# Row transform in halves, and idle matmuls of ones at the end of the weight phase, in a fused Fourier layer and 3x3 convolution

## The chip, the cores and the metric

The kernel runs on the 8 cores of one Trainium2 chip. Each core computes one of the 8 images by itself, and nothing passes between cores. The metric is the device time of the slowest core in microseconds.

## What is computed

The input `x` is (8, 256, 256, 64), channels last, float32. Two layers follow each other, each with a residual; `_gn` is a group normalisation over pairs of channels and all pixels.

```python
def _L0_conv_ref(u, w_pos_r, w_pos_i, w_neg_r, w_neg_i):
    u_ft = jnp.fft.rfft2(u, axes=(1, 2))
    top = einsum('bxyi,ioxy->bxyo', u_ft[:, :32, :32, :], w_pos)
    bot = einsum('bxyi,ioxy->bxyo', u_ft[:, h - 32:, :32, :], w_neg)
    # out_ft is zero but for top and bot
    return jnp.fft.irfft2(out_ft, s=(h, w), axes=(1, 2))
x = x + _L0_conv_ref(_gn(x), ...)
x = x + conv3x3(_gn(x), L1_conv_kernels)      # padding 1, 64 -> 64 channels
```

So only 64 row frequencies (kx) and 32 column frequencies (ky) live; each has its own complex 64x64 weight matrix.

## The kernel before, in words

Four parts run one behind the other, each a block of its own with a barrier at its end.

`setup` loads constants and the 3x3 kernels. `phase_a` reads the image and makes the 64x32 modes by dense transforms.

`phase_m` multiplies the modes with their weights. 64 MB of weights arrive in 64 DMAs of 1 MB, two for each ky (`NKY` = 32, `NBK` = 2). `multiply(n)` on TensorE waits for such a DMA and runs one group of four float32 matmuls side by side, each with a 128x32 stationary operand and 512 columns (L588), into banks 4 to 7. VectorE picks the wanted blocks out (L703) and sums them (L706). Every eight ky `turn_modes` brings the result into the layout `oc` (L617, banks 2 and 3 in turn), and ScalarE and VectorE take and square it; `cross_modes` (L603, banks 0 and 1) makes the companion half of `om`. Behind the last group of the last ky come VectorE's pick and sum, then L603, L617 and the barrier.

`phase_b` does all else, and its fill is what the change rearranges. The pieces are:

- `over_kx(d)` (L904), the row transform: a matmul for each channel pair, with the modes `om` as 128x128 stationary operand and the table `eh` of 256 image rows as moving one. A step `d` is four such matmuls into a pair of banks, eight steps in all, over the bank pairs 4, 6 and 2 in turn.
- `take_t(d)`: ScalarE (L1013) and VectorE (L1129) copy the step's result to `th`, two pieces of 64x512 each. ScalarE alone takes all four pieces of step 1.
- `over_ky(h)` (L921), the column transform of 8 image rows: four float32 matmuls with half of the array's rows each, into bank pair 0 and 2 in turn (`y_bank_of`). It waits until `add_pixels` of h - 2 is done; the first one waits for every take.
- `add_pixels(h)` (L1139; `first_parts`, L1146 to L1152, for h = 0 in halves) adds the image and makes the residual `yb`. GpSimd's `parts(h)` (L1228 to L1230) makes Winograd-like sums and differences `vb`; for h = 0 VectorE makes them itself.
- `high(h)` on ScalarE (L1022, L1026) and `low(h)` on VectorE (L1162; `low_first`, L1157) split `vb` scaled by the norm into a high and a low float16 part.
- `product(k, i)` (L949): block k of the 3x3 convolution, four parts i into banks 4 to 7, each of three products (high x high, low x high, high x low). There are 33 blocks (`NBLK`); `plus_minus` (ScalarE, L1036), `join_sums` and `join_sides` (VectorE, L1173, L1183) make the output of a block, and a DMA stores it.
- Between the takes run the scalar steps of the norm: `group_sums` (L888), `variance` (L1086 to L1090), `norm_sum` (L892), `root_sd`, `root_fro`, `scales` (L1100 to L1114), and the scaling of the 3x3 weights: `scaled_weights` (ScalarE, L1001), `centre` (VectorE, L1121), `high_weights` (ScalarE, L1005), then GpSimd's L1234.

Nothing plans the order: each engine does its list as written out, and semaphores hold it. TensorE's list in the fill is over_kx 0 and 1, group_sums, over_kx 2 and 3, norm_sum, over_kx 4 to 7, over_ky 0 to 3; then for each block k two parts of the product, over_ky(k + 4), the other two parts. VectorE's list in the fill ends with the takes, `first_parts(0)` and `(1)`, `add_pixels(1)`, `low_first(0)` and `(1)`, `add_pixels(2)`, `add_pixels(3)`.

Of the kernel before, what the change touches and what calls it, by code (L numbers as in the profile page):

```python
# [35 lines left out]
CW = {}  # L36
# [486 lines left out]
def phase_m(nc, w_all, cst_in, late_consts_in, ps, cst, con, ident, ones, mean0, dev0, room, late, xc, om, oc, terms, stat, w_in):  # L523
# [8 lines left out]
    NBK = KB // KI  # L532
    BANKS, M0, S0 = 4, 4, 2
    NOT = NKY // 8
    STEPS = 8 + (NOT - 1) + 5 + 2

# [9 lines left out]
    with ExitStack() as ctx:  # L546
# [28 lines left out]
        @block.tensor  # L575
        def _(pe):
            def multiply(n):
                pe.wait_ge(s_ready, n + 1)
                for k in range(NBK):
                    g = NBK * n + k  # L580
                    pe.wait_ge(w_in[g % SLOTS], g // SLOTS * 16 + 16)
                    w = weight_slot(room, late, g).rearrange("p (q e) -> p q e", q=TQ)
                    if g >= BANKS:

                        pe.wait_ge(o_evac, g - BANKS + 1)
                    for tq in range(TQ):

                        last = nc.tensor.matmul(ps[32 * tq:32 * tq + KB * NCOL, M0 + g % BANKS, :],  # L588
                                                st[:, n % 2, KB * tq:KB * (tq + 1), :].rearrange("p k n -> p (k n)"),
                                                w[:, tq, :], start=True, stop=True)  # L590
                    last.then_inc(o_done, 1)

            def cross_modes(p):
# [176 lines left out]
def phase_b(nc, x_b, out, late_consts_in, ps, con, halves, taps, w_sq, dev0, om, oc, xc, terms, stat):  # L770
# [22 lines left out]

    CT = 4
    NT = C // 2 // CT
    T_BANKS = (4, 6, 2)
    T_ACT = (1,)
    N_TDVE = NT - len(T_ACT)
    t_bank_of = lambda d: T_BANKS[d % len(T_BANKS)]
    LAST_KY = NKY // 8 - 1  # L800

    CV = 4
    y_bank_of = lambda h: 2 * (h % 2)
    with ExitStack() as ctx:
# [34 lines left out]
        def banks_of(h):  # L839
            return ps[:, y_bank_of(h):y_bank_of(h) + 2, :].rearrange("p b (k w) -> p (b k) w", k=2)  # L840

# [9 lines left out]
        def t_views(d, a, e):  # L851

            src = ps[64 * a:64 * a + 64, t_bank_of(d):t_bank_of(d) + 2, :]
            src = src.rearrange("p b (i m e r) -> p e m r (b i)", i=2, m=NH, e=2)[:, e, :, :, :]
            c = C // 2 * a + CT * d
            return th[64 * e:64 * e + 64, :, :, c:c + CT], src

# [26 lines left out]
        def _(pe):  # L884
# [9 lines left out]
            def over_kx(d):  # L894

                if d == T_BANKS.index(2):
                    pe.wait_ge(oc_even, 1)
                    pe.wait_ge(oc_odd, 1)
                if d >= len(T_BANKS):
                    before = d - len(T_BANKS)  # L900
                    pe.wait_ge(t_act, before + 1)
                    pe.wait_ge(t_dve, before + 1 - sum(i <= before for i in T_ACT))
                for i in range(CT):
                    last = nc.tensor.matmul(ps[:, t_bank_of(d) + i // 2, i % 2 * H:(i % 2 + 1) * H],  # L904
                                            om[:, CT * d + i, :, :, :].rearrange("p a f y -> p (a f y)"), eh, start=True, stop=True)
                last.then_inc(t_done, 1)

            def over_ky(h):

                if h == 0:  # L910
                    pe.wait_ge(squares_done, 1)
                    pe.wait_ge(fro_ready, 1)
                    pe.wait_ge(t_act, NT)
                    pe.wait_ge(t_dve, N_TDVE)
                if h >= 2:

                    pe.wait_ge(y_added, h)
                for k in range(2):
                    for e in range(2):
                        mine = slice(64 * e, 64 * e + 64)  # L920
                        last = nc.tensor.matmul(ps[:, y_bank_of(h) + e, k * W:(k + 1) * W],  # L921
                                                th[mine, h, 2 * k:2 * k + 2, :].rearrange("p r c -> p (r c)"), fi[mine, :],
# [3 lines left out]
            def product(k, i):  # L926

                if i == ORDER[0]:
                    pe.wait_ge(z_lo, min(k, NH - 1) + 2)
                    if k == 0:  # L930
                        pe.wait_ge(wh_made, 1)
                        pe.wait_ge(wl_made, 1)

                if k > 0 and i == 1:
                    pe.wait_ge(pm_made, k)
# [21 lines left out]
            pe.wait_ge(late_consts_in, 16)  # L957
            for d in range(2):
                over_kx(d)
            group_sums()  # L960
            for d in range(2, 4):
                over_kx(d)
            norm_sum()
            for d in range(4, NT):
                over_kx(d)
            for h in range(LEAD):
                over_ky(h)
            for k in range(NBLK):
                for i in ORDER[:2]:
                    product(k, i)  # L970
                if k + LEAD < NH:
                    over_ky(k + LEAD)
                for i in ORDER[2:]:
                    product(k, i)

        @block.scalar
        def _(act):
# [66 lines left out]
            take_t(2)  # L1044
            root_fro()
            take_t(3)
            take_t(4)
            scaled_weights()
            take_t(5)
            high_weights()  # L1050
            take_t(6)
            take_t(7)
            high_first(0)
            high_first(1)
            high(1)
            for k in range(NBLK):
                plus_minus(k)
                if k + 2 < NH:
                    high(k + 2)

        @block.vector
        def _(dve):
# [126 lines left out]
            take_t(0)  # L1189
            variance()  # L1190
            take_t(2)
            frobenius()
            take_t(3)
            scales()
            take_t(4)
            centre()
            for d in range(5, NT):
                take_t(d)
            dve.wait_ge(cleared, 1)
# [68 lines left out]
```

## Time and profile before

| what | us |
|---|---|
| runs of the kernel before | 526.46, 528.01, 545.95 (median 528.01) |
| the profiled execution, its own time | 527.47 |
| its span, slowest core (core 7) | 525.7 |
| spans of the other cores | 522.8 to 524.9 |
| mean granted clock of TensorE, cores | 0.80 to 0.81 |
| TensorE busy / VectorE / ScalarE / GpSimd, core 7 | 418.7 / 416.8 / 174.1 / 221.6 |

The span is from the first to the last instruction of the core. A float32 matmul shows as two MATMUL records, each with its LDWEIGHTS, so counts of records are twice the counts of matmuls. PEclk is the clock granted to TensorE as a share of full speed. In a timeline a group is a run of the same instruction, with its start and busy time, and in brackets how long its engine sat idle before it and what ended that. A row of windows gives the stretch, its length, the busy time and count of PE, PEld, DVE, ACT and POOL, the granted clock, the DMA engines' busy share and GB/s.

### The profile page before, as it was taken

The numbers are of one execution on the slowest core, as the hardware profiler recorded it, in microseconds if no ns is written. First come the engines' busy times: TensorE is split into PE (matmuls) and PEld (weight loads), VectorE is DVE, ScalarE is ACT, GpSimd is POOL, SyncE is SP. The second block draws the span as 40 slices with busy tenths as digits, with TensorE's granted clock in tenths as the row PEclk, the third lists the DMA queues.
The fourth block names the chain that finished last, engine by engine and source line by source line (L and its number), as shares of the span: only waits on it lengthen the run. The fifth ranks groups of instructions, "written<-read, shape, count | busy, mean of one in ns | idle before, by whom it ended". The sixth has DMA issues, their size and how long they took to land. (4 is left out here: it accounts for less than half of the span.)

```text
span 525.7 us, 5637 instructions; the slowest of 8 cores (522.8 to 525.7 us)
## 1 busy us (share of the span) xinstructions
PE 418.7 (80%) x2103; PEld 174.7 (33%) x2103; DVE 416.8 (79%) x512; ACT 174.1 (33%) x188; POOL 221.6 (42%) x103
## 2 busy tenths in 40 slices
PE   0685797566575756676687799999999999999996
PEld 0221353111211201021076344445444444545453
DVE  1687673699999886686658899877877788999995
ACT  0576612100200200020065444533543454555551
POOL 0046500000000000000001799988898888999950
PEclk9999998686776665565588588888888889999999
DMA  8999999999999999999452324433442344552223
GB/s 229 346 337 339 340 339 334 344 342 341 344 340 326 334 347 340 344 342 340 140 140 101 122 99 140 162 138 143 160 150 91 120 160 161 160 161 80 81 80 132
DMA packets 24299, 119.17 MB, mean 227 GB/s; under 512 B 3280, under 2 KB 3664, under 8 KB 11984
## 3 DMA queue, kind: packets, MB, share of 16 engines
q1 hardware_dynamic: 24272, 118.81, 66.5%
q8 instruction: 17, 0.28, 0.2%
q14 instruction: 10, 0.08, 0.1%
HBM read 101.89 MB, written 16.91 MB: 226 GB/s over the span
## 5 line engine op out<-in xcount | busy, mean ns | idle before, releaser
L1234 POOL TENSOR_TENSOR b_wl<-b_wt,b_wh 128x1024 f16<-128x1024 f32 x1 | 2.1, 2127 | 219.3 <-ACT b_wh L1005 219.3
L1162 DVE SCALAR_TENSOR_TENSOR b_zl<-b_vb,b_sc,b_zh 128x2048 f16<-128x2048 f32 x31 | 87.5, 2823 | 2.2 <-ACT b_zh L1022 2.2
L949 PE MATMUL ps<-b_zh,b_wh 128*128 128x512 f16 (+2 forms) x288 | 85.0, 387 | 3.0 <-DVE b_zl L1157 1.9
L949 PE MATMUL ps<-b_zl,b_wh 128*128 128x512 f16 (+2 forms) x288 | 84.8, 387 | 0.0
L949 PE MATMUL ps<-b_zh,b_wl 128*128 128x512 f16 (+2 forms) x288 | 84.7, 386 | 0.0
L1036 ACT ACTIVATE b_pm<-ps,stat,b_sc 128x512 f32<-128x512 f32 (+1 forms) x66 | 47.2, 766 | 110.8 <-PE ps L949 97.7
L588 PE MATMUL ps<-room,cst 128*32 128x512 f32 x256 | 47.1, 848 | 35.0 <-DVE cst L695 21.4
L1228 POOL TENSOR_TENSOR b_vb<-b_yb 128x1024 f32<-128x1024 f32 x31 | 61.6, 1987 | 25.9 <-DVE b_yb L1139 25.6
L1230 POOL TENSOR_TENSOR b_vb<-b_yb 128x512 f32<-128x512 f32 x31 | 72.5, 2338 | 0.0
L588 PE MATMUL ps<-late,cst 128*32 128x512 f32 x256 | 49.7, 886 | 26.2 <-DVE cst L695 9.8
L1022 ACT ACTIVATE b_zh<-b_vb,b_sc 128x2048 f16<-128x2048 f32 x31 | 62.0, 1999 | 12.2 <-POOL b_vb L1230 12.2
L703 DVE TENSOR_TENSOR m_picked<-ps,cst 128x512 f32<-128x512 f32 x64 | 43.4, 700 | 28.2 <-PE ps L588 27.2
L1229 POOL TENSOR_TENSOR b_vb<-b_yb 128x512 f32<-128x512 f32 x31 | 65.1, 2100 | 0.0
L706 DVE TENSOR_REDUCE om<-m_picked 128x64 f32<-128x1024 f32 x32 | 61.5, 1920 | 1.1
L1183 DVE SCALAR_TENSOR_TENSOR b_ob<-ps,b_sc,b_ob 128x1024 f32<-128x1024 f32 (+1 forms) x33 | 41.4, 1256 | 24.5 <-PE ps L949 24.1
L921 PE MATMUL ps<-cst,b_th 64*128 64x256 f32 x256 | 41.8, 453 | 4.6 <-DVE b_yb L1146 1.8
L1173 DVE SCALAR_TENSOR_TENSOR b_ob<-ps,b_sc,b_pm 128x1024 f32<-128x1024 f32 (+1 forms) x33 | 41.2, 1248 | 1.3 <-ACT b_pm L1036 1.3
L353 PE MATMUL ps<-room,cst 128*64 128x512 f32 x128 | 31.9, 631 | 12.7 <-DMA room<-x 9.6
L949 PEld LDWEIGHTS ps<-b_zh,b_wl 128*128 128x128 f16 x288 | 30.1, 105 | 33.8 <-issue 19.6
L949 PEld LDWEIGHTS ps<-b_zl,b_wh 128*128 128x128 f16 x288 | 30.1, 104 | 33.9 <-issue 19.7
L949 PEld LDWEIGHTS ps<-b_zh,b_wh 128*128 128x128 f16 x288 | 27.2, 102 | 41.3 <-issue 25.5
L510 POOL TENSOR_TENSOR late<-late 128x2048 f32<-128x2048 f32 x5 | 22.7, 4550 | 39.8 <-ACT late L397 39.8
(147 smaller groups left out, 377.6 us busy)
## 6 DMA issues: line engine op xcount, KB each, us to landing
room<-w_all SPq DMA_DIRECT2D x32, 1024.0 KB, 12.6
late<-w_all SPq DMA_DIRECT2D x32, 1024.0 KB, 12.5
room<-x SPq DMA_DIRECT2D x16, 1024.0 KB, 18.5
b_xt<-x_b SPq DMA_DIRECT2D x16, 1024.0 KB, 5.7
out<-b_ob SPq DMA_DIRECT2D x32, 512.0 KB, 3.1
cst<-constants SPq DMA_DIRECT2D x1, 680.5 KB, 7.3
kw<-kernels SPq DMA_DIRECT2D x2, 144.0 KB, 7.4
cst<-constants SPq DMA_DIRECT2D x1, 229.5 KB, 12.3
```

What stands on the lines that cost most here:

```text
L588: last = nc.tensor.matmul(ps[32 * tq:32 * tq + KB * NCOL, M0 + g % BANKS, :], st[:, n % 2, KB * tq:KB * (tq + 1), :].rearrange("p k n -> p ...
L703: nc.vector.tensor_tensor(picked[:, n % 2, k, :, :], ps[:, M0 + g % BANKS, :].rearrange("p (i o) -> p i o", i=KI), mask, ALU.mult).then_in ...
L706: nc.vector.tensor_reduce(om[:, :, :, 0, n], picked[:, n % 2, :, :, :].rearrange("p k i (a o) -> p o a (k i)", a=2), AX.X, ALU.add).then_i ...
L921: last = nc.tensor.matmul(ps[:, y_bank_of(h) + e, k * W:(k + 1) * W], th[mine, h, 2 * k:2 * k + 2, :].rearrange("p r c -> p (r c)"), fi[mi ...
L949: last = nc.tensor.matmul(ps[:, CV + i, at * PH:(at + len(pairs)) * PH], w[:, part, 2 * side:2 * side + 2, :].rearrange("p q o -> p (q o)" ...
L1022: nc.scalar.activation(z_slot(zh, h), v_slot(h), ACT.Copy, scale=col["rstd"]).then_inc(z_hi, 1)
L1036: last = nc.scalar.activation(pm[:, side, 0:n], ps[:, CV + 1, 0:n], ACT.Identity, scale=scale, bias=mean)
L1162: v.scalar_tensor_tensor(z_slot(zl, h), v_slot(h), col["rstd"], z_slot(zh, h), ALU.mult, ALU.subtract).then_inc(z_lo, 1)
L1183: v.scalar_tensor_tensor(both, ps[:, CV + 2:CV + 4, 0:n], col["inv_f"], both, ALU.mult, ALU.add).then_inc(out_joined, 1)
L1228: nc.gpsimd.tensor_tensor(vb[:, h % VB, :, 0:2, :], cols[:, :, :, 0:PH], cols[:, :, :, 1:1 + PH], ALU.subtract)
L1229: nc.gpsimd.tensor_tensor(vb[:, h % VB, :, 2, :], even, odd, ALU.add)
L1230: nc.gpsimd.tensor_tensor(vb[:, h % VB, :, 3, :], even, odd, ALU.subtract).then_inc(v_made, 1)
```

## The change

Weight phase: behind each of the last six groups of L588 (ky 29, 30 and 31) TensorE runs two float32 matmuls with `ones` (128x128) as stationary operand and 512 columns of the constants (`fi`, `ident`, `pair_re`) into bank 2, which nobody reads. Ahead of the first one it waits until the squares of the third turned group are made.

Row transform: a step is now eight matmuls of 128 columns (`CT` = 8, `HH` = 128), that is, eight channel pairs for half of the image rows, so steps 0 to 3 make rows 0 to 127 and steps 4 to 7 rows 128 to 255. The column transform's first one waits for steps 0 to 3 alone, the one of h = 16 for the rest. Steps 4 and 5 stand between the first column transforms, steps 6 and 7 in the middle of blocks 2 and 5. ScalarE takes steps 1, 4, 5, 6 and 7 alone, VectorE shares 0, 2 and 3. The column transforms have one bank pair (0 and 1) in place of two, and each waits for `add_pixels` of h - 1.

```diff
@@ phase_m
+    IDLE_BANK, RUNNING_FROM = 2, NKY - 3
+            def keep_running(count):
+                for _ in range(count):
+                    nc.tensor.matmul(ps[:, IDLE_BANK, :], ones[:, :], cst[:, CW["fi"][0]:CW["pair_re"][1]], start=True, stop=True)
...
                     last.then_inc(o_done, 1)
+                    if n >= RUNNING_FROM:
+                        if g == NBK * RUNNING_FROM:
+                            pe.wait_ge(squares_done, NOT - 1)
+                        keep_running(2)
@@ phase_b
-    CT = 4
-    NT = C // 2 // CT
-    T_BANKS = (4, 6, 2)
-    T_ACT = (1,)
+    CT = 8
+    NTH = C // 2 // CT
+    HH = H // 2
+    T_BANKS = (4, 6, 2, 4, 6, 4, 2, 2)
+    T_ACT = (1, 4, 5, 6, 7)
+    T_AT = {2: 6, 5: 7}
+    t_before = lambda d: max((i for i in range(d) if T_BANKS[i] == T_BANKS[d]), default=None)
+    n_dve = lambda d: sum(i not in T_ACT for i in range(d + 1))
-    y_bank_of = lambda h: 2 * (h % 2)
...
+                if t_before(d) is not None:
+                    pe.wait_ge(t_act, t_before(d) + 1)
+                    pe.wait_ge(t_dve, n_dve(t_before(d)))
                 for i in range(CT):
-                    last = nc.tensor.matmul(ps[:, t_bank_of(d) + i // 2, i % 2 * H:(i % 2 + 1) * H],
-                                            om[:, CT * d + i, :, :, :].rearrange("p a f y -> p (a f y)"), eh, start=True, stop=True)
+                    last = nc.tensor.matmul(ps[:, T_BANKS[d] + i // 4, i % 4 * HH:(i % 4 + 1) * HH],
+                                            om[:, CT * (d % NTH) + i, :, :, :].rearrange("p a f y -> p (a f y)"),
+                                            eh[:, d // NTH * HH:(d // NTH + 1) * HH], start=True, stop=True)
@@ over_ky
-                    pe.wait_ge(t_act, NT)
-                    pe.wait_ge(t_dve, N_TDVE)
-                if h >= 2:
-                    pe.wait_ge(y_added, h)
+                if h % (NH // 2) == 0:
+                    d = NTH * (h // (NH // 2) + 1) - 1
+                    pe.wait_ge(t_act, d + 1)
+                    pe.wait_ge(t_dve, n_dve(d))
+                if h >= 1:
+                    pe.wait_ge(y_added, h + 1)
@@ product, then TensorE's list
+                if k == 0 and i == ORDER[0]:
+                    pe.wait_ge(t_act, T_BANKS.index(2, NTH))
...
-            for d in range(2):
-                over_kx(d)
+            over_kx(0)
+            over_kx(1)
             group_sums()
-            for d in range(2, 4):
-                over_kx(d)
+            over_kx(2)
             norm_sum()
-            for d in range(4, NT):
-                over_kx(d)
-            for h in range(LEAD):
-                over_ky(h)
+            over_kx(3)
+            over_ky(0)
+            over_kx(4)
+            over_ky(1)
+            over_kx(5)
+            over_ky(2)
+            over_ky(3)
             for k in range(NBLK):
                 for i in ORDER[:2]:
                     product(k, i)
                 if k + LEAD < NH:
                     over_ky(k + LEAD)
+                if k in T_AT:
+                    over_kx(T_AT[k])
@@ ScalarE's list
             take_t(2)
             root_fro()
+            scaled_weights()
             take_t(3)
+            high_weights()
+            high_first(0)
             take_t(4)
-            scaled_weights()
+            high_first(1)
             take_t(5)
-            high_weights()
-            take_t(6)
-            take_t(7)
-            high_first(0)
-            high_first(1)
             high(1)
             for k in range(NBLK):
...
+                if k in T_AT:
+                    take_t(T_AT[k])
@@ VectorE's list
             take_t(0)
             variance()
+            frobenius()
             take_t(2)
-            frobenius()
+            scales()
+            centre()
             take_t(3)
-            scales()
-            take_t(4)
-            centre()
-            for d in range(5, NT):
-                take_t(d)
```

## Rows read from the trace of the kernel before

**Rows 1.** The page: the 40 slices.

```profile
PEclk9999998686776665565588588888888889999999
```

**Rows 2.** Chain that ended last, core 7: start us, length us, what.

```profile
296.33 4.66 PE ps L949 x12
...
324.10 1.27 PE ps L921 x8
325.37 6.41 PE ps L949 x30
...
476.80 1.06 PE ps L921 x8
477.86 5.30 PE ps L949 x30
```

**Rows 3.** Windows of core 7.

```profile
264.60:268.00 3.40, 3.05 (x35) 2.39 (x35) 0.84 (x4) 1.31 (x4) 0.00 (x0) 0.50 0.00 0
268.00:272.80 4.80, 4.80 (x24) 4.20 (x23) 3.82 (x14) 4.10 (x9) 0.00 (x0) 1.00 0.72 234
272.80:291.90 19.10, 14.95 (x68) 11.88 (x66) 15.09 (x35) 12.14 (x20) 2.13 (x1) 0.81 0.34 107
291.90:302.20 10.30, 7.95 (x26) 3.95 (x28) 8.12 (x6) 3.75 (x4) 9.80 (x6) 0.50 0.47 156
...
380.00:433.00 53.00, 53.00 (x247) 24.45 (x245) 42.44 (x28) 22.97 (x21) 44.42 (x21) 0.81 0.35 129
...
435.50:480.00 44.50, 44.50 (x249) 22.02 (x248) 43.80 (x28) 23.39 (x21) 43.13 (x21) 1.00 0.48 154
```

**Rows 4.** Windows of core 0.

```profile
299.80:433.30 133.50, 133.50 (x608) 60.72 (x605) 110.27 (x71) 58.85 (x52) 117.08 (x56) 0.81 0.36 132
433.70:520.00 86.30, 85.14 (x464) 41.58 (x462) 82.92 (x54) 43.74 (x42) 69.21 (x33) 1.00 0.33 122
```

**Rows 5.** Timeline of PE, 244 to 271: start, busy us, engine, line, form, count, [idle before].

```profile
244.37 1.94 PE L588 MATMUL ps<-late,cst 128*32 128x512 f32 x8 [1.54 <-issue]
...
259.41 1.92 PE L588 MATMUL ps<-late,cst 128*32 128x512 f32 x8 [0.52 <-DMA late<-w_all]
264.06 0.72 PE L603 MATMUL ps<-om,cst 128*128 128x256 f32 x2 [2.72 <-DVE om L706]
264.71 2.01 PE L617 MATMUL ps<-cst,om 128*32 128x128 f32 x32
...
267.07 4.16 PE L904 MATMUL ps<-cst,om 128*128 128x256 f32 x16 [0.35 <-PEq L546]
```

**Rows 6.** Timeline of PE: three full-array f32 groups, at clocks 1.00, 1.00 and 0.81.

```profile
62.03 7.20 PE L364 MATMUL ps<-cst,late 128*128 128x128 f32 x64 [0.82 <-DVE late L477]
70.06 7.41 PE L311 MATMUL ps<-om,cst 128*128 128x512 f32 x16 [0.83 <-ACT a_gh L404]
...
275.34 8.67 PE L904 MATMUL ps<-cst,om 128*128 128x256 f32 x32
```

**Rows 7.** Timeline of ACT in the fill.

```profile
271.27 2.40 ACT L1013 ACTIVATE b_th<-ps 64x512 f32<-64x512 f32 x4 [0.15 <-PE ps L904]
...
278.96 1.15 ACT L1001 ACTIVATE b_wt<-taps,b_sc 128x1024 f32<-128x1024 f32 x1
```

**Rows 8.** Timeline of DVE in the fill.

```profile
270.27 1.40 DVE L1129 COPY b_th<-ps 64x512 f32<-64x512 f32 x2
...
271.96 0.16 DVE L1089 SCALAR_TENSOR_TENSOR b_sc<-b_sc 128x1 f32<-128x1 f32 x1
...
280.15 0.71 DVE L1121 SCALAR_TENSOR_TENSOR b_wt<-cst,b_sc,b_wt 64x128 f32<-64x128 f32 x2 [0.32 <-ACT b_wt L1001]
...
289.04 0.68 DVE L1146 TENSOR_TENSOR b_yb<-ps,b_xt 128x512 f32<-128x512 f32 x1
...
292.17 4.11 DVE L1157 SCALAR_TENSOR_TENSOR b_zl<-b_vb,b_sc,b_zh 128x1024 f16<-128x1024 f32 x2
```

**Rows 9.** Timeline of PE in the fill.

```profile
285.59 2.39 PE L921 MATMUL ps<-cst,b_th 64*128 64x256 f32 x16 [1.58 <-DVE b_th L1129]
```

More of the change, by code:

```diff
@@ L792, in phase_b @@
     LEAD = 4
-    CT = 4
-    NT = C // 2 // CT
-    T_BANKS = (4, 6, 2)
-    T_ACT = (1,)
-    N_TDVE = NT - len(T_ACT)
-    t_bank_of = lambda d: T_BANKS[d % len(T_BANKS)]
+    CT = 8
[6 more added lines that the diff above has]
+    n_dve = lambda d: sum(i not in T_ACT for i in range(d + 1))
     LAST_KY = NKY // 8 - 1
     CV = 4
-    y_bank_of = lambda h: 2 * (h % 2)
     with ExitStack() as ctx:
@@ L839, in banks_of @@
         def banks_of(h):
-            return ps[:, y_bank_of(h):y_bank_of(h) + 2, :].rearrange("p b (k w) -> p (b k) w", k=2)
+            return ps[:, 0:2, :].rearrange("p b (k w) -> p (b k) w", k=2)
         def z_slot(t, h, rows=slice(0, RP)):
@@ L851, in t_views @@
         def t_views(d, a, e):
[L853 to L856, printed above, removed]
+            src = ps[64 * a:64 * a + 64, T_BANKS[d]:T_BANKS[d] + 2, :]
+            src = src.rearrange("p b (i m e r) -> p e m r (b i)", i=CT // 2, m=NH // 2, e=2)[:, e, :, :, :]
+            c = C // 2 * a + CT * (d % NTH)
+            m = NH // 2 * (d // NTH)
+            return th[64 * e:64 * e + 64, m:m + NH // 2, :, c:c + CT], src
         @block.sync
@@ L898, in over_kx @@
                     pe.wait_ge(oc_odd, 1)
[L899 to L902, printed above, removed]
+                if t_before(d) is not None:
+                    pe.wait_ge(t_act, t_before(d) + 1)
+                    pe.wait_ge(t_dve, n_dve(t_before(d)))
                 for i in range(CT):
-                    last = nc.tensor.matmul(ps[:, t_bank_of(d) + i // 2, i % 2 * H:(i % 2 + 1) * H],
-                                            om[:, CT * d + i, :, :, :].rearrange("p a f y -> p (a f y)"), eh, start=True, stop=True)
+                    last = nc.tensor.matmul(ps[:, T_BANKS[d] + i // 4, i % 4 * HH:(i % 4 + 1) * HH],
+                                            om[:, CT * (d % NTH) + i, :, :, :].rearrange("p a f y -> p (a f y)"),
+                                            eh[:, d // NTH * HH:(d // NTH + 1) * HH], start=True, stop=True)
                 last.then_inc(t_done, 1)
@@ L920, in over_ky @@
                         mine = slice(64 * e, 64 * e + 64)
-                        last = nc.tensor.matmul(ps[:, y_bank_of(h) + e, k * W:(k + 1) * W],
+                        last = nc.tensor.matmul(ps[:, e, k * W:(k + 1) * W],
                                                 th[mine, h, 2 * k:2 * k + 2, :].rearrange("p r c -> p (r c)"), fi[mine, :],
```

## The prediction

> **What bounds the kernel now.** I read the page's slices first [rows 1]: the clock granted to TensorE (PE) is full for six slices, wavers between 5 and 8 until the twenty-third (about 300 us), stays at 8 until about 434 us and is full after it. The chain that ended last says the same [rows 2]: from 302 us it is nothing but the image convolution (L949) and the column transform (L921), one block after another, 1.27 + 6.41 = 7.68 us a block at first and 1.06 + 5.30 = 6.36 us late. So from the first product at 296.33 [rows 2] every microsecond that PE gets more or less to do is a microsecond of the end, and a change earlier counts by how much it moves that first product. The windows of the clock [rows 3, 4] give the reason for the two block lengths: granted 0.81 (the 2.4 GHz level, cut) from 272.8 us, 1.00 (2.4 GHz) from 435.5 us on core 7; on core 0 the change is at 433.5. Before 302.2 lies a stretch of 0.50 (1.2 GHz), 291.9 to 302.2, after the pauses of the fill. Ahead of all that, the weight phase is bound by the weights' arrival: PE does a group of four matmuls in 1.9 us and waits for the next DMA; the last six groups start from 244.37 to 259.41, 3.0 us apart [rows 5].
>
> **The change part by part.** All is set against the profiled execution: span 525.7, its time 527.5, so 1.8 us lie around the span; the median of the three runs, 528.0, is 0.5 above it.
>
> *A. Idle matmuls (L588's loop).* Twelve f32 matmuls of 512 columns with a 128x128 operand, two behind each of the last six groups. The nearest row is L311, 128x512 f32: 16 records in 7.41 us, less a tail of some 0.4, is 0.43 us a record at clock 1.00 [rows 6]. A matmul is two records, so a pair costs 1.7 us at 1.00 and 3.4 us at 0.50. The groups cost 1.93 us a piece at 0.50 [rows 5], about 1.7 of streaming, 0.85 at 1.00. At 0.50 a round is 1.7 + 3.4 = 5.1 us against 3.0 between arrivals, so PE falls behind until the clock rises. PE at work almost without a pause from 264.06 had 1.00 at 268, and at work from 296.33 had 0.81 at 302.2 [rows 2, 3, 5]. So I put the rise 4 to 6 us behind 244.37: 249.5. By hand: group 1 244.4 to 246.1, pair to 249.5, then rounds of 0.85 + 1.7 plus 0.1 to 0.3 for the two turns between the column-tiled and the full operand (L603's two records of 256 columns stream some 0.45 at 1.00, half of L311's, and L617 follows 0.65 behind its start [rows 5]: at most 0.2 a turn), the small cross matmul 0.4 once. The sixth group ends at 261.2 to 262.4, against 261.33 now. I take 0.3 us later. Behind it come DVE's pick and sum, for which L603 waits until 264.06, then L603 and L617; the last pair of idle matmuls is over before that and costs nothing. L617's 2.01 us ran at 0.50 [rows 3, 5]; at 1.00 its streaming halves, 0.85 less. Sum of A: +0.3 - 0.85 = -0.6 (ends: -1.3 and +2). The Trainium skill speaks against this part (TensorEngine Tiling (Array Packing), Key Properties): changing the tiling mode drains TensorE. The trace agrees in kind, with the up to 0.2 us between L603 and L617; without the rule A would be 0.3 better.
>
> *B. Row transform in halves (L904), fill.* Same multiplications: 64 matmuls of 128 columns in place of 32 of 256, and 128 weight loads in place of 64. Now 32 records take 8.67 us, 0.27 each [rows 6]. Does a 128-column record wait for its weight load? The transposes L364 load 128x128 f32 and stream 128 columns, 64 records in 7.20 us, 0.11 each at 1.00 [rows 6], so load hides there; at 0.81 that is 0.134. A step of eight matmuls is then 16 x 0.134 = 2.1 us, as long as a step of four before (8 x 0.27). If load and stream ran one behind the other it would be 4.3; I take 2.1, the nearest row. What changes is the order. Start of the phase is T (267.07 now, 266.5 after A). Times behind T, with ACT's takes at 0.6 a piece (2.40 for four [rows 7]), DVE's at 0.7 (1.40 for two) and DVE's scalar operations at 0.16 to 0.2 [rows 8]: steps 0 and 1 to 3.6; DVE comes to its first take at 3.2 as now (270.27), has taken 0 at 4.6, the variance (four operations) at 5.2; step 2 and the norm's sum to 6.2; ACT takes 1 (four pieces) 4.0 to 6.4, root, takes 2 to 7.8, root to 8.0; DVE's scales (ten operations in five dependent steps) to 9.5; ACT scales the weights 1.15 [rows 7] to 10.7; DVE centres 0.7 [rows 8] to 11.5 and only then takes 3, to 12.9. The first column transform starts at T + 13.1 where it now starts at T + 18.5 (285.59 [rows 9]): 5.4 us won. But not kept. From that start U: its result after 1.4, DVE's second half-add ends 4.1 behind U (285.59 to 289.04 + 0.68 [rows 8, 9]); PE puts step 4 into that gap (2.1 to 3.4 us), column transform 1 at U + 4.2 to 4.8, step 5, transform 2. Transform 3 now has banks 0 and 1 alone and waits for add_pixels(2), and that stands in DVE's queue behind both low_first (4.11 us [rows 8]): add_pixels(1) to U + 7.4, low_first to 11.5, add_pixels(2) to 12.7, transform 3 to 14.1, and the first product, which is queued behind it on PE, at U + 14.1 = T + 27.3 (26.7 to 28.1). Now it is T + 29.3. Sum of B: -1.9 (ends -2.6 and +0.5; if loads don't hide, steps 4 and 5 bring it to +2).
>
> *C. Clock in block 0.* Now block 0 starts with 5.9 us at 0.50 (296.33 to 302.2), worth some 2.3 us against 0.81. After the change PE pauses about 4.7 us before transform 0 and 3.4 us before transform 3, so the fall to 0.50 stays likely, but the dense stretch starts 1.4 us ahead of the product. -0.5 (0 to -2.3).
>
> *D. Steps 6 and 7 in blocks 2 and 5.* They lie in the stretch where PE never waits, at 0.81: 2 x 2.1 = +4.3 us, all on the path (3.5 at 1.00; 8.6 if loads don't hide). Their takes go to ACT, 2.4 us more in a block of 7.7; of 380 to 433 ACT was busy 22.97 us, DVE 42.44 and PE all 53.00 [rows 3], so ACT has the room and PE has none. The one bank pair for the column transforms I cost at nothing in the loop: the wait now asks for the add that DVE ends in the block before, and DVE has a fifth of its time free at 0.81. At 1.00 it is busy 43.80 of 44.50 [rows 3], so that cover is thin there; were it gone, a block would be DVE's, some 0.1 longer, +1.3 over the last 13.
>
> *E. End of the 0.81 stretch.* On core 7 it ends 162.7 us behind its start (272.8 to 435.5 [rows 3]), and on core 0 at 433.5 [rows 4], while PE is fully busy. If its length is kept and the row transform starts it 0.6 to 1.3 us earlier, the end comes that much earlier: worth 17% of that, -0.2.
>
> Sum: -0.6 - 1.9 - 0.5 + 4.3 - 0.2 = +1.1, span 526.8, time 528.6. What tail and fill win, 3.2 us with C and E, is paid back by 4.3 in the loop. Own range of this case: 525.5 to 532.
>
> **Rivals.**
> *R1, the cut comes earlier.* The 0.81 stretch began at 272.8, after full-array f32 work (L904) had run at 1.00 from 268 [rows 3]. If the idle matmuls, full-array f32 too, bring it on near 252, it ends near 414: the 20 us until 434 run blocks of 6.4 instead of 7.7, -3.3 us; the weights' tail at 0.81 gives +1.2 back. Time 526.5. Against it: one operand is all ones, and half of the other is an identity and a mask. The Trainium skill (TensorE: Matmul & The Clock Gate, Part 1) says of this peak-current cut that operands of all ones don't trip it, and that it holds while the load lasts; the second part this trace does not bear out (PE 100% busy across the release), the first no run here shows, and by it R1 falls.
> *R2, slower: PE stays at 0.50 beneath the idle matmuls.* Place: the six rounds from 244.37. If the rise needs another kind of work, each round is 5.1 to 5.3 us: the sixth group ends near 272.8 instead of 261.3, +11.5 us, and everything behind it moves. It decides if the clock isn't up by about 251; at 255 it costs some 3. Time 540. For it: 0.50 is what the phase had from 244 on. Against: L904's dense f32 raised it.
> *R3, PE doesn't go cold in the fill*, since steps 4 and 5 fill the gaps: block 0 and the transforms at 0.81, 2 us more won. Time 526.5.
> *R4, the cut comes late.* The row transform is now spread between waits; if its stretch at 1.00 doesn't trip it but the loop's steps do, the full 162 us fall on the loop instead of 131: 30 x 17% = +5. Time 533.5.
> *R5, no cut at all.* The loop ran 85 us at 1.00 without one [rows 3, 4]; if nothing trips it, 131 us become 108. Time 506.
> *R6, loads don't hide* (the change doesn't do what halves promise): D 8.6, B +2: time 536.5.
>
> **How the numbers follow.** Main case 0.52, R1 0.13, R3 0.13, R4 0.07, R2 0.05, R5 0.05, R6 0.05. The predicted time is the main case's, 528.6. The range 523.5 to 534.0 takes in R1, R3 and R4 and leaves R2, R5 and R6 out. Faster by over 2% (about what a measurement of this kernel tells from no change) is R5 and a little of other kinds: 0.07; slower by over 2% R2 and half of R6: 0.07; within 2%: 0.86.
>
> **What would show it.** Right: in the weights' tail PE without gaps and a clock of 1.00 before 255; L617 about 1.1 us long; the first column transform near 279.6 and the first product near 294, with a wait of transform 3 on L1139; 16 records of L904 in 2.1 us in two blocks; a release near 432 to 435. Wrong: the last L588 group later than 263; a first product earlier than 291 or later than 297; L904 records 0.2 us or more apart; a 0.81 stretch that begins elsewhere than 268 to 273.

## The result, and the profile after

| | kernel before | kernel after |
|---|---|---|
| runs (us) | 526.46, 526.78, 528.01, 545.95 | 530.07, 530.09, 530.51, 531.23 |
| median | 527.4 | 530.3 |
| profiled execution: its time, span | 527.47, 525.7 (core 7) | 531.23, 529.3 (core 2) |

The ratio is 1.006, with an interval of 1.003 to 1.009: slower by some 3 us, where +1.1 was forecast (528.6 us). Disturbed executions, such as the one of 545.95, are left out of it.

The first thing to read is the spans and granted clocks of the cores, because they no longer agree with each other:

```profile
core 0: 503.3 us, clock 0.859
...
core 2: 529.3 us, clock 0.809
...
core 4: 505.6 us, clock 0.865
...
core 6: 526.9 us, clock 0.826
...
```

The second core of each pair is within 3 us of its neighbour. Four cores end some 20 us ahead of the others. Before, all eight ended between 522.8 and 525.7. The windows of the two kinds, core 2 and then core 0, show why (the column behind the five engines is the granted clock):

```profile
238.00:249.30 11.30, 8.73 (x28) 1.61 (x20) 6.81 (x11) 0.00 (x0) 0.00 (x0) 0.50 1.01 336
249.30:262.60 13.30, 13.30 (x60) 3.89 (x59) 7.33 (x9) 0.39 (x1) 0.00 (x0) 1.00 0.49 170
262.60:273.30 10.70, 9.55 (x92) 7.73 (x89) 7.23 (x19) 5.45 (x12) 0.00 (x0) 1.00 0.44 137
273.30:280.10 6.80, 2.60 (x20) 2.38 (x18) 4.27 (x18) 5.16 (x10) 0.00 (x0) 0.81 0.87 249
280.10:286.90 6.80, 6.12 (x26) 5.16 (x28) 4.42 (x9) 1.97 (x3) 2.12 (x1) 0.50 0.00 0
...
293.70:300.50 6.80, 6.04 (x19) 2.83 (x20) 4.62 (x3) 3.45 (x3) 6.80 (x5) 0.50 0.29 82
300.50:435.10 134.60, 134.60 (x625) 64.01 (x624) 101.64 (x69) 61.16 (x59) 108.70 (x55) 0.81 0.37 131
435.10:527.00 91.90, 89.61 (x486) 43.39 (x484) 87.61 (x57) 46.07 (x44) 72.75 (x34) 1.00 0.36 122
```

```profile
246.60:262.60 16.00, 15.31 (x63) 4.55 (x62) 9.84 (x11) 0.38 (x1) 0.00 (x0) 1.00 0.48 160
262.60:276.90 14.30, 9.80 (x102) 9.08 (x102) 8.41 (x35) 10.01 (x20) 0.00 (x0) 0.98 0.59 221
...
290.50:297.30 6.80, 6.06 (x20) 2.74 (x20) 4.62 (x3) 3.45 (x3) 6.80 (x5) 0.53 0.22 67
297.30:501.00 203.70, 200.96 (x1110) 100.24 (x1108) 196.30 (x125) 107.14 (x102) 185.37 (x88) 1.00 0.39 141
```

Core 2 is cut to 0.81 at 273.3, in the row transform, and released 162 us later at 435.1 (with two spells of 0.50 in between), just as core 7 was before [rows 3]. Core 0 is not cut behind 250 us, and its loop runs at 1.00 from end to end. Earlier in the kernel it had been at 0.81 too (25.1 to 95.5 us, for one), as core 2 had, so it is only the second cut that it escapes. The metric is the slowest core, so the four free cores bring nothing. The account of the sum below compares cut cores with cut cores.

PE's timeline on core 2 is the counterpart of [rows 5, 9] (line numbers have moved: the groups L588 are L594, the idle matmuls L581, L603 is L613, L617 is L627, row transform L915, column transform L935, product L966):

```profile
244.06 1.94 PE L594 MATMUL ps<-late,cst 128*32 128x512 f32 x8 [1.69 <-issue]
245.93 3.66 PE L581 MATMUL ps<-cst,ones 128*128 128x512 f32 x4
249.52 1.07 PE L594 MATMUL ps<-late,cst 128*32 128x512 f32 x8
250.51 1.98 PE L581 MATMUL ps<-cst,ones 128*128 128x512 f32 x4
...
258.68 1.07 PE L594 MATMUL ps<-late,cst 128*32 128x512 f32 x8
259.68 1.99 PE L581 MATMUL ps<-cst,ones 128*128 128x512 f32 x4
261.59 1.07 PE L594 MATMUL ps<-late,cst 128*32 128x512 f32 x8
262.58 1.98 PE L581 MATMUL ps<-cst,ones 128*128 128x512 f32 x4
265.39 0.70 PE L613 MATMUL ps<-om,cst 128*128 128x256 f32 x2 [0.82 <-DVE om L716]
266.02 1.30 PE L627 MATMUL ps<-cst,om 128*32 128x128 f32 x32
267.65 3.81 PE L915 MATMUL ps<-cst,om 128*128 128x128 f32 x32 [0.33 <-PEq L547]
...
271.44 2.05 PE L915 MATMUL ps<-cst,om 128*128 128x128 f32 x16
...
273.49 2.40 PE L915 MATMUL ps<-cst,om 128*128 128x128 f32 x16
280.78 2.08 PE L935 MATMUL ps<-cst,b_th 64*128 64x256 f32 x8 [4.88 <-DVE b_th L1150]
282.79 3.78 PE L915 MATMUL ps<-cst,om 128*128 128x128 f32 x16
...
294.46 2.08 PE L935 MATMUL ps<-cst,b_th 64*128 64x256 f32 x8 [2.86 <-DVE b_yb L1160]
296.47 0.93 PE L966 MATMUL ps<-b_zh,b_wh 128*128 128x512 f16 x2
```

Read it from the top: in the weights' tail PE no longer pauses from 244 on, the clock rises to 1.00 at 249.3, and then a group and its pair of idle matmuls take 2.91 us (258.68 to 261.59). The one long pause of the fill is still 4.88 us, now ahead of the first column transform at 280.78. That transform and step 4 behind it, and later transform 3, run at 0.50. The first product is at 296.47, where it was before at 296.33 [rows 2].

From the first product to the end the chain that ended last decides, on core 2 (start, length, what):

```profile
315.92 1.27 PE ps L935 x8
317.19 2.35 PE ps L915 x16
319.54 6.30 PE ps L966 x24
325.84 1.27 PE ps L935 x8
...
341.20 1.27 PE ps L935 x8
342.48 2.35 PE ps L915 x16
344.83 6.30 PE ps L966 x24
...
462.05 5.29 PE ps L966 x24
```

A block with a transform step in it is 9.92 us long (315.92 to 325.84), where its neighbours are 7.68: 2.24 us more, twice.

### The profile page after: what moved, and what is told of

Read it like the earlier page. It is cut to its first block and busy times, and to the rows that moved or that the text cites. A ratio compares the mean times of both kernels' runs of the same rounds, so it can differ in the third digit from the quotient of the medians.

```text
span 529.3 us, 5815 instructions; the slowest of 8 cores (503.3 to 529.3 us)
## 1 busy us (share of the span) xinstructions
PE 433.9 (82%) x2191; PEld 184.1 (35%) x2191; DVE 407.1 (77%) x504; ACT 179.2 (34%) x196; POOL 217.6 (41%) x103
## 5 line engine op out<-in xcount | busy, mean ns | idle before, releaser
L966 PE MATMUL ps<-b_zh,b_wh 128*128 128x512 f16 (+2 forms) x288 | 84.7, 386 | 1.2 <-DVE b_ob L1204 1.0
L966 PE MATMUL ps<-b_zl,b_wh 128*128 128x512 f16 (+2 forms) x288 | 84.7, 386 | 0.0
L966 PE MATMUL ps<-b_zh,b_wl 128*128 128x512 f16 (+2 forms) x288 | 84.3, 385 | 0.0
L1183 DVE SCALAR_TENSOR_TENSOR b_zl<-b_vb,b_sc,b_zh 128x2048 f16<-128x2048 f32 x31 | 83.3, 2686 | 0.0
L1246 POOL TENSOR_TENSOR b_vb<-b_yb 128x1024 f32<-128x1024 f32 x31 | 59.6, 1923 | 35.2 <-DVE b_yb L1160 35.0
L594 PE MATMUL ps<-room,cst 128*32 128x512 f32 x256 | 46.0, 834 | 33.5 <-DVE cst L705 19.4
L1248 POOL TENSOR_TENSOR b_vb<-b_yb 128x512 f32<-128x512 f32 x31 | 70.5, 2273 | 0.0
L1247 POOL TENSOR_TENSOR b_vb<-b_yb 128x512 f32<-128x512 f32 x31 | 65.2, 2102 | 0.0
L594 PE MATMUL ps<-late,cst 128*32 128x512 f32 x256 | 46.3, 830 | 21.0 <-DVE cst L705 9.9
L935 PE MATMUL ps<-cst,b_th 64*128 64x256 f32 x256 | 42.3, 455 | 7.7 <-DVE b_th L1150 4.9
L353 PE MATMUL ps<-room,cst 128*64 128x512 f32 x128 | 36.3, 707 | 10.2 <-DMA room<-x 7.2
L966 PEld LDWEIGHTS ps<-b_zl,b_wh 128*128 128x128 f16 x288 | 30.1, 104 | 33.8 <-issue 19.0
L966 PEld LDWEIGHTS ps<-b_zh,b_wl 128*128 128x128 f16 x288 | 30.0, 104 | 33.7 <-issue 19.0
L966 PEld LDWEIGHTS ps<-b_zh,b_wh 128*128 128x128 f16 x288 | 27.2, 103 | 38.9 <-issue 24.9
L1160 DVE TENSOR_TENSOR b_yb<-ps,b_xt 128x1024 f32<-128x1024 f32 x31 | 37.5, 1210 | 3.2 <-PE ps L935 3.2
```

The costliest lines, as they stand in the source:

```text
L935: last = nc.tensor.matmul(ps[:, e, k * W:(k + 1) * W], th[mine, h, 2 * k:2 * k + 2, :].rearrange("p r c -> p (r c)"), fi[mine, :], start=T ...
L966: last = nc.tensor.matmul(ps[:, CV + i, at * PH:(at + len(pairs)) * PH], w[:, part, 2 * side:2 * side + 2, :].rearrange("p q o -> p (q o)" ...
L1183: v.scalar_tensor_tensor(z_slot(zl, h), v_slot(h), col["rstd"], z_slot(zh, h), ALU.mult, ALU.subtract).then_inc(z_lo, 1)
L1246: nc.gpsimd.tensor_tensor(vb[:, h % VB, :, 0:2, :], cols[:, :, :, 0:PH], cols[:, :, :, 1:1 + PH], ALU.subtract)
L1247: nc.gpsimd.tensor_tensor(vb[:, h % VB, :, 2, :], even, odd, ALU.add)
L1248: nc.gpsimd.tensor_tensor(vb[:, h % VB, :, 3, :], even, odd, ALU.subtract).then_inc(v_made, 1)
```

## The experiments

Twelve runs of ten kernels, in four sessions. "Cut" means a core granted 0.81 behind 250 us. The cut always took both cores of a pair (0 and 1, 2 and 3, 4 and 5, 6 and 7). From the second session on it costs a core some 20 us or more of span, so pairs can be counted by their spans too. The sessions differ in how often they cut. In the first one the traced cuts last some 15 us at most, and the kernel before takes 517.1 us. In the second all pairs are cut in all 13 runs of the kernel before (528.2 us), in the third 38 of 72 pairs over 18 runs (532.5 us), in the fourth 11 of 28 over 7 (530.4 us). The second and the fourth have the same chip number on record, so the chip alone does not set it.

**First session: one part of the change alone.** In e4 step 1 waits for the odd modes, step 2 stands behind the norm's sum and step 3 behind the scales; ScalarE's `root_fro` and VectorE's `scales` stand ahead of their takes of step 2 (the diff leaves that out, and in e2 the wait that goes with the idle matmuls).

```diff
@@ e1, made from the kernel before
+                    if n >= RUNNING_FROM:
+                        if g == NBK * RUNNING_FROM:
+                            pe.wait_ge(squares_done, NOT - 1)
+                        keep_running(2)
@@ e2, made from the kernel after
-                        keep_running(2)
@@ e3, made from the kernel after
-                    nc.tensor.matmul(ps[:, IDLE_BANK, :], ones[:, :], cst[:, CW["fi"][0]:CW["pair_re"][1]], start=True, stop=True)
+                    nc.tensor.matmul(ps[:, IDLE_BANK, :], con("fw"), con("fi").unsqueeze(1).broadcast_to([P, 2, 256]), start=True, stop=True)
@@ e4, made from the kernel after
...
             over_kx(0)
+            pe.wait_ge(oc_odd, 1)
             over_kx(1)
             group_sums()
-            over_kx(2)
             norm_sum()
+            over_kx(2)
+            pe.wait_ge(f_ready, 1)
             over_kx(3)
```

Idle matmuls alone. Expected: 

> The kernel before with the idle matmuls alone (row transform as before). By the sum of the prediction (part A as the profile after shows it: sixth group 0.75 us later, L617 0.7 us shorter) the time moves by 0 to -0.5 us from the kernel before, and all eight cores show the 0.81 stretch, since the 17 us of dense row transform are back: spans 522 to 526 on every core. Rival: it is the idle matmuls that spare pairs of cores the cut; then here too some pairs end near 500 and the others near 525.

Halves alone. Expected: 

> The kernel after without the idle matmuls. If the halves (8 us of dense row transform and then a wait, instead of 17 us on end) are what spares pairs of cores the 0.81 stretch, some pairs end near 505 here as well, and the slowest core is within 1 us of the kernel after: 529.5 to 531. If the idle matmuls are what spares them, all cores end at 526 to 530. In either case the weights' tail is 0.7 us shorter and L617 back at 2.0 us.

Idle matmuls on real numbers. Expected: 

> The kernel after with cosines (fw) in place of ones as stationary operand of the idle matmuls, and the cosine table fi twice as moving one. If what starts the 0.81 stretch is full-array float32 work on real data at 1.00, it starts here near 250 to 255 on all cores, ends near 414, and the slowest core gains 3.3 less 1.2 us: 527 to 529, with no core near 505. If the data do not matter, nothing changes against the kernel after: some pairs near 505, the slowest 529.5 to 531.

Spread. Expected: 

> The kernel after with the four row-transform steps of the fill spread out: step 1 waits for the last turned modes, the norm's sum stands ahead of step 2, step 3 waits for the scales, and ScalarE and VectorE do root and scales ahead of their takes of step 2. No stretch of dense row transform is over 3.6 us. If the cut needs more than about 5 us of it on end, no pair of cores is cut and the slowest core ends at 504 to 509. If the cut counts the work and not its density, the spans stay as after (some 503, some 526 to 529) and the time is 529 to 530, the first column transform being 0 to 1 us earlier.

Measured, medians: 516.8, 518.8, 519.4 and 517.2 us, beside 517.1 for the kernel before. With cuts that short all four times lie within 0.5% of it, so what counts here is the stages. From the start of the first of the last six weight groups to the row transform it is 22.6 to 24.0 us with idle matmuls (e1), 22.7 to 23.5 without (e2), 22.5 to 23.5 in the kernel before. The idle matmuls win no time in their own stage. From the row transform to the first column transform it is 17.1 to 17.8 in e1, 13.1 to 14.1 in e2, 12.2 to 12.3 in e4. As to the cut itself, under idle matmuls with `ones` as stationary operand no core was cut, in any profile of the study. With real numbers in both operands one pair of four was, in the midst of the idle stretch (e3, core 4, where the clock was 0.81 from 256.6 to 262.0):

```profile
254.01 1.98 PE L581 MATMUL ps<-cst 128*128 128x512 f32 x4
255.92 1.11 PE L594 MATMUL ps<-late,cst 128*32 128x512 f32 x8
256.96 2.39 PE L581 MATMUL ps<-cst 128*128 128x512 f32 x4
```

The same four records are 1.98 us before the cut and 2.39 in it. In e1 all eight cores were cut within the row transform (from 273 to 275 us until 283 to 286); in e4 none was between 250 and 300 us. On cores 0 to 3 of e2, e3 and e4, which had escaped in the fill, a cut of 15.2 us then came at 313 to 318 instead, 1.5 to 4.5 us behind the start of step 6 in the loop. These cores of e1, cut in the fill and without steps in the loop, had none there. So a cut spared early came late; no run tells whether the steps in the loop brought it.

**Second session: the steps in the loop.**

The kernel after, unchanged. Expected: 

> The kernel after, unchanged, next to the runs it is to be compared with, since the last call ran on a chip with another pattern of the granted clock. By the sum of the prediction, corrected by what its profile showed (A 0, B -0.8, C -0.7, D +4.5, E -0.2): 2 to 4 us above the kernel before (1.004 to 1.008). If the cut at the first step inside the loop, which that chip showed in three kernels with these steps, is the rule, another 2.6 us on the cores it hits.

Steps 6 and 7 left out on TensorE (e5), so that part of the image is not transformed.

```diff
-                if k in T_AT:
-                    over_kx(T_AT[k])
...
-                act.wait_ge(t_done, d + 1)
+                act.wait_ge(t_done, min(d + 1, 6))
```

Expected: 

> The kernel after without TensorE's row-transform steps 6 and 7 (rows 128 to 255 of 32 of the 64 channels are then not transformed; their takes stay and copy what the banks hold). If D is right, 16 records in 2.35 us twice and nothing hidden, blocks 2 and 5 are as long as their neighbours and the time is 4.5 us below the kernel after, 1 to 2 us below the kernel before. If the steps also start a cut of the clock, as on the last chip, 0.81 for 15 us in their wake goes with them and the gain is 6 to 8 us. If other work hides them, it is under 2 us.

All eight steps in the fill (e6), and that without idle matmuls, with add_pixels(2) between the two halves of `low_first`, and with `root_fro` and `scales` placed as in e4 (e7). The diffs leave out the steps' removal from the loop and ScalarE's takes, which follow the new order.

```diff
@@ e6, made from the kernel after
-    T_BANKS = (4, 6, 2, 4, 6, 4, 2, 2)
-    T_AT = {2: 6, 5: 7}
+    T_BANKS = (4, 6, 2, 4, 6, 2, 4, 6)
...
             over_kx(3)
-            over_ky(0)
             over_kx(4)
-            over_ky(1)
             over_kx(5)
+            over_ky(0)
+            over_kx(6)
+            over_ky(1)
+            over_kx(7)
@@ e7, made from e6
-                        keep_running(2)
...
             low_first(0)
-            low_first(1)
             add_pixels(2)
+            low_first(1)
```

e6, expected: 

> The kernel after with all eight steps in the fill: steps 4 and 5 in the pause ahead of the first column transform, 6 and 7 between the first three column transforms, ScalarE's takes in that order. Worked out from the rows of after: first product 25.5 to 27.5 us behind the phase's first matmul (28.5 now, 29.1 before) and no extra 4.5 us in the loop, so 2 to 4 us below the kernel before and 5 to 7 below after. Rival: the pauses of the fill were not PE's to fill, since ScalarE takes four pieces (2.4 us) of five steps alone; then the first product is at 29 or later and the time is no better than before.

e7, expected: 

> As e6_all_in_fill, without the idle matmuls, with root and scales ahead of the takes of step 2 (first column transform 11.9 to 12.3 behind the phase's start, as the spread kernel had) and with VectorE's add_pixels(2) between the two low_first, which ends the wait of the fourth column transform (2.9 us idle in the profile after). First product 24 to 25.5 behind the phase's start, so 3.5 to 5 us below the kernel before (ratio 0.990 to 0.993). If the wait on add_pixels(2) was not what held the first product, it is no better than e6_all_in_fill.

Measured: the kernel after took 530.6 us again, 2.4 above the kernel before beside it, but one of its four runs was at 511.5 with all pairs uncut (cores 502.9 to 509.4), and 2 of 4 pairs were cut in each of the others. e5 took 528.2 us, ratio to the kernel before 0.9996 (0.9968 to 1.0024), so by the median it is 2.4 us below the kernel after, where 4.5 was expected. Compared like with like, the expected size is nearly there. Its pairs were cut in 26 of 48 cases; from the start of the row transform to the end of the span a cut core takes 257.7 us, where cut cores of the kernel after take 261.1 to 261.8, and an uncut one 233.4 to 234.4 in place of 238.1 to 238.7. On cut core 4 of e5 the chain's blocks are all alike:

```profile
313.64 6.41 PE ps L966 x24
320.05 1.27 PE ps L935 x8
```

So the two steps cost 3.7 us (cut cores) to 4.6 us (uncut ones) by removal, and 4.5 by the chain; the spread of e5's twelve runs (523.8 to 546.4) hid part of it.

e6 took 524.8 us. Its first product comes 26.4 to 27.2 us behind the start of the row transform (after: 28.1 to 28.8), though two more steps stand ahead of it, and its span ends 255.7 to 256.2 us behind that start, where it was 258 to 260 before and 261.1 to 261.8 on cut cores after. The fill's pauses take the steps in. On core 0:

```profile
265.82 3.81 PE L914 MATMUL ps<-cst,om 128*128 128x128 f32 x32 [0.37 <-PEq L547]
...
292.23 0.87 PE L965 MATMUL ps<-b_zh,b_wh 128*128 128x512 f16 x2
```

e7 took 523.6 us, ratio 0.990 (0.988 to 0.993), with 19 of its 20 pairs cut. The product came at 23.9 to 26.6, the earliest on core 6, whose pair was not cut:

```profile
268.32 4.11 PE L910 MATMUL ps<-cst,om 128*128 128x128 f32 x32 [0.32 <-PEq L547]
...
292.18 0.55 PE L961 MATMUL ps<-b_zh,b_wh 128*128 128x512 f16 x2 [1.16 <-DVE b_zl L1173]
```

**Third session: repeats, and the two combined.**

e7 again. Expected: 

> The reordered version unchanged, on another chip session, to see whether its gain over the kernel before (ratio 0.990, interval 0.988 to 0.993) stands where the cuts of the clock last otherwise. Theory (order gain, the same on every chip: no transform step in the loop, column transforms 5 us earlier): on a chip whose kernel before takes 527 to 528 us it takes 523 to 525 us; on one whose kernel before takes 517 us, 512 to 515 us. Rival (the gain is one of the cut's timing alone): 527 to 529 us or no ratio below 1 at the second kind of chip.

e4 again. Expected: 

> The kernel after with its row transform spread over waits (step 1 behind the odd modes, step 2 behind the norm's sum, step 3 behind the scales; steps 6 and 7 still in blocks 2 and 5). Theory (the cut to 0.81 needs two to four dense steps at 1.00, so that a spread transform spares the fill, and the first loop step or none brings it): no core is cut before 300 us; where cuts last some 160 us the loop is still cut, since step 6 and the third block meet it, and the time is 524 to 531 us, or near 505 to 508 us if nothing behind 300 us brings it. Rival (the cut comes whatever the spacing): cut within 6 us of the transform's end on all pairs and 529 to 532 us.

e8: e7's lists with e4's spacing, and the first column transform between steps 3 and 4. It has no idle matmuls.

```diff
             over_kx(0)
+            pe.wait_ge(oc_odd, 1)
             over_kx(1)
             group_sums()
-            over_kx(2)
             norm_sum()
+            over_kx(2)
+            pe.wait_ge(f_ready, 1)
             over_kx(3)
+            over_ky(0)
             over_kx(4)
             over_kx(5)
-            over_ky(0)
-            over_kx(6)
             over_ky(1)
+            over_kx(6)
             over_kx(7)
```

Expected: 

> The reordered version with its eight transform steps spread as well: step 1 behind the odd modes, 2 behind the norm's sum, 3 behind the scales, then the first column transform, steps 4 and 5, the second column transform, steps 6 and 7. Theory (only dense float32 steps at 1.00 bring the cut, never the loop): no core at 0.81 at any time after 250 us, spans near 498 to 503 us and a median of 500 to 505 us. Rival (a cut comes all the same, on at least one pair, at steps 4 and 5 or 6 and 7): the slowest core at 519 to 523 us, and a median of 521 to 526 us, as the reordered version or 1 us above it.

| | us | ratio to before | pairs cut | runs with none cut |
|---|---|---|---|---|
| before | 532.5 | | 38 of 72 | 0 of 18 |
| e7 again | 527.7 | 0.991 (0.987 to 0.996) | 21 of 36 | 0 of 9 |
| e4 again | 511.8 | 0.963 (0.956 to 0.970) | 0 of 16 | 4 of 4 |
| e8 | 530.9 | 0.998 (0.994 to 1.002) | 27 of 48 | 0 of 12 |

e7's gain held. e4, which adds two waits to the kernel after and changes the order of a few small instructions, ran 20.7 us below the kernel before: its clock on core 2 is that of an uncut core, and so it is on all eight:

```profile
251.50:270.60 19.10, 17.98 (x99) 6.15 (x98) 9.91 (x11) 0.77 (x2) 0.00 (x0) 1.00 0.41 141
270.60:295.80 25.20, 16.48 (x130) 14.43 (x132) 19.92 (x47) 17.66 (x30) 7.92 (x4) 1.00 0.52 168
295.80:299.30 3.50, 3.50 (x12) 1.17 (x11) 2.20 (x2) 2.46 (x2) 3.50 (x3) 0.51 0.07 9
299.30:435.00 135.70, 135.70 (x760) 68.87 (x759) 129.38 (x83) 74.58 (x71) 135.35 (x65) 1.00 0.51 159
```

The long stretch carries 760 PE records in 135.7 us where core 2 of the kernel after has 625 in 134.6. The missing cut is enough to explain the whole of that gain: an uncut run of the kernel before took 510.9 us (fourth session). e8 refutes the theory that it was built on, that spaced steps bring no cut. Its windows on cut core 2:

```profile
269.60:273.10 3.50, 3.14 (x37) 2.27 (x36) 0.59 (x4) 1.07 (x3) 0.00 (x0) 0.51 0.00 0
273.10:277.10 4.00, 3.55 (x33) 3.47 (x32) 3.59 (x11) 3.35 (x8) 0.00 (x0) 1.00 0.62 203
277.10:286.70 9.60, 6.70 (x44) 5.89 (x45) 5.41 (x23) 6.71 (x12) 1.06 (x1) 0.81 0.79 245
```

It meets the row transform at 0.50, is granted 1.00 at 273.1, during steps 0 and 1, and is cut at 277.1, before its order differs from e4's. What e4 has there and e8 lacks is the idle matmuls, and with them a TensorE that has been at 1.00 for some 20 us (251.5 on). That was the reason to try e9.

**Fourth session: is it the idle matmuls?** e9 is e4 without the idle matmuls.

```diff
-                    if n >= RUNNING_FROM:
-                        if g == NBK * RUNNING_FROM:
-                            pe.wait_ge(squares_done, NOT - 1)
-                        keep_running(2)
```

Expected: 

> The spread kernel (which ran at 511.8 us, no core cut, beside a kernel before of 532.5 us) without its idle matmuls of ones. Theory (the idle matmuls matter: TensorE then meets the row transform at 0.50, is granted 1.00 in the midst of steps 0 and 1 and is cut within some 4 us, as in the reordered kernel with spread steps): some or all pairs of cores at 0.81 from 273 to 278 us, those cores end at 524 to 530 us, and the median is 526 to 531 us where the kernel before takes 527 to 533 us. Rival (the spacing of the steps alone spares the clock): no core at 0.81 behind 250 us on any pair, spans 503 to 508 us, median 509 to 513 us. On a chip whose kernel before takes 517 us, where cuts last 5 to 15 us, neither is told apart.

Measured: 509.8, 511.4, 534.0 and 534.8 us (median 522.7, between the two forecasts); 5 of 16 pairs were cut, and two runs of four had no cut. The kernel before, in the same session, had 11 of 28 pairs cut and one run of seven without (510.9 us). The profiled run was an uncut one, and its core 0 takes the ground from what I read in e8:

```profile
272.40:274.00 1.60, 1.58 (x7) 1.60 (x8) 1.47 (x6) 1.51 (x4) 0.00 (x0) 0.51 0.00 0
274.00:297.90 23.90, 15.22 (x123) 13.30 (x123) 18.72 (x42) 16.12 (x26) 7.71 (x4) 1.00 0.54 176
```

It too meets the row transform at 0.50 and is granted 1.00 within step 0 or 1, and it is not cut. Nor does density decide: core 0 of e7 in the third session does its first six steps back to back, at 1.00 from 274.0 on, and ends at 504.1 us uncut. So none of the theories holds as written. Spacing without idle matmuls (e8 and e9) was cut in 32 of 64 pairs, the kernel before beside them in 49 of 100. With them no core of the four runs of the third session was cut (spans 503.1 to 512.7 us). Idle matmuls without spacing were cut in 14 of 32 pairs (the kernel after). That speaks for needing both parts, but the four runs are few, e4 and e9 did not run side by side, and sessions differ in how often they cut. In the first session e4 had cuts in the loop and won nothing. That both parts are needed is likely, not shown; what decides between two pairs that run the same kernel stays open.

## Why the prediction was right or wrong

The sign of the small sum was right, but it came out at about +2.9 where +1.1 was forecast. Two of its steps were mis-sized, in the same direction, and one rival came true on half of the chip. By the steps:

*A, idle matmuls: predicted -0.6, measured 0 to +0.2.* The clock came when I said (249.3 against 249.5), L627 shrank nearly as I said (1.30 us from 2.01, by 0.7 where 0.85 was forecast), and the idle matmuls streamed 0.43 us a record. The round was mis-sized: 2.91 us against my 2.65 to 2.85, and hardly less than the 3.0 between arrivals, because group and pair show 1.07 and 1.98 with their turns. Some 2.5 us behind after the first pair at 0.50, PE never caught up: the sixth group starts 16.6 to 17.6 us behind the first, where it was 14.8 to 15.5. The term called +0.3, taken from a working whose own ends lay at -0.1 and +1.1, was about +1.1, and ate what L627 gave. The Trainium skill's rule that a change of tiling mode drains TensorE (TensorEngine Tiling (Array Packing), Key Properties) agrees in kind with the longer round; no run here separates it.

*B, halves in the fill: predicted -1.9, measured some -0.8* (-0.6 from core 7 before to the mean of the cut cores, -0.9 from mean to mean; one core differs from another by up to 2 us before). The order worked: the first column transform comes 13.0 to 13.1 us behind the start (predicted 13.1, before 18.0 to 19.5), and transform 3 waits for add_pixels (L1160) behind low_first, as named. The error is the clock of what follows. I priced the transforms at 0.81, where transform 0 (2.08 us), step 4 (3.78) and transform 3 (2.08) ran at 0.50, because PE had paused 4.88 and 2.86 us ahead of them. I had written down both pauses in step C and did not carry their 0.50 into B. The first product stands at 28.1 to 28.8 behind the start, not 27.3. The second profile of the kernel after has the counterpart: on core 7 the first spell of 0.50 lasts 3.4 us (279.4 to 282.8) in place of 6.8, step 4 takes 2.58 us and transform 3 1.36, and the first product stands at 27.0, where the other seven cores have 28.2 to 28.8.

*C, clock in block 0: predicted -0.5, measured -0.7.* *D, steps 6 and 7: predicted +4.3, measured +4.5* by the chain and +3.7 to +4.6 by removal. Weight loads hide behind 128-column streams: sixteen records in 2.05 us at 1.00, 2.40 at 0.81. R6 is refuted. *E, predicted -0.2*: the stretch kept its length, 162 us, and the term stands. The sum as measured is about +2.9: D's 4.5 against 1.5 to 1.7 from B, C and E, with A at nothing. The cut cores bear it out as a whole: from the start of the row transform to the end of the span they take 261.4 us in the mean, where the eight cores before take 258.6. Two of the signs set down beforehand missed with it: the first product is at 296.47 on core 2, not near 294, and L627 takes 1.30 us, not 1.1.

*Rivals.* R1 fell: ones at 1.00 from 249.3 to 262.6 brought no cut. The Trainium skill (TensorE: Matmul & The Clock Gate, Part 1) says that all-ones operands don't trip the cut. This trace and e1 agree, with ones in one of the two operands: no core was cut there, and in e3, with data in both, one pair of four was. It is one trace, in which three pairs with data were not cut either. The same section says that the cut holds while the load lasts: core 2 of the kernel after, PE 134.60 of 134.60 us busy, was released at 435.1, so that part the trace does not bear out. The main case's sign for the cut, a stretch at 0.81 that begins between 268 and 273, held on the cut cores (270.8 to 273.3) and on no other. R2 fell at 249.3, R3 at 280.1 (0.50 again). R4, a late cut, was seen only in the first session, as 15.2 us in the loop. R5, no cut at all, is what four cores showed in the profiled run and all eight in one of the eight runs of the kernel after, at 511.5 us (my price was 506). I gave it 0.05 and took it for all or nothing. That was the real gap in the analysis: I read one traced core of a kernel whose cores all agreed, and never asked what happens when the pairs part.

## What to carry to other kernels

Where the metric is the slowest core, a change that frees some cores of a clock cut shows nothing in the time; read every core's span and clock, compare cut with cut, and count how often each is cut. Price every matmul behind a pause at the clock that the pause leaves. Work moved out of a stage full of pauses into one where the engine never waits costs its whole length (4.5 us here), and with all steps in the fill the kernel was faster than either version (e7, 0.990, on cut cores too). With idle matmuls of ones and spaced steps it was faster still where cuts are long (e4, 0.963, four runs without a cut) and no faster where they are short (517.2 us against 517.1).

## What the runs showed of the hardware

- The cut to 0.81 took pairs of cores: in the profile after, cores 2, 3, 6 and 7 were cut while 0, 1, 4 and 5 ran the same loop at 1.00, worth 18 to 26 us of span.
- The same kernel was cut more or less often by session: 52 of 52, 38 of 72 and 11 of 28 pairs of the kernel before. In the traces of sessions where it takes 527 to 533 us a cut lasts some 160 us, and ends while TensorE is fully busy. In the four traces of the session where it takes 517 us, cuts behind 250 us last some 15 us at most and come again and again on cores 4 to 7.
- An uncut loop of float16 products and column transforms ran at 1.00 for 204 us (core 0, 297.3 to 501.0) without bringing a cut. Behind 250 us the cuts began in or just behind the float32 row transform (269.7 to 277.6 us), but for one pair of e3 under idle matmuls with data (256.6) and those of the first session's loop.
- A full-array f32 record of 128 columns takes 0.13 us at 1.00 (16 in 2.05) and 0.15 at 0.81 (16 in 2.40), with its weight load hidden.
